# A graph network with routed attention: first score row moved ahead of the value product's last step, weight splits of the opening moved to two other engines, and three smaller moves

## The chip, the cores and the metric

One core of one Trainium2 chip runs the whole program in one launch. Times are microseconds on the device. A kernel is measured by the median of several executions, and one execution is also taken by the hardware profiler.

## The reference, cut to what matters

A tensor of 1250 rows by 512 features goes through a two-layer graph network and then through an attention block with a routed choice of experts.

```python
edge_index = jnp.stack([src, dst])                  # 41250 edges
x = x + gnn(layernorm(x), edge_index)
x = x + ffn(layernorm(x)[None])
...
def sage_conv(x, edge_index, W_l, b_l, W_r):
    agg = segment_sum(x[src], dst) / maximum(cnt, 1.0)[:, None]
    return agg @ W_l.T + b_l + x @ W_r.T
# gnn: sage_conv, relu, sage_conv
...
# ffn, 8 heads of 64 features
pooled = x.mean(axis=1)
h = gelu(pooled @ router_w1.T + router_b1)
route = softmax(h @ router_w2.T + router_b2)
idx_s, idx_t = argmax(route[:, :4]), argmax(route[:, 4:])
spatial_out = attention(ln(x), idx_s)               # one of 4 experts
temporal_out = causal_attention(ln(x), idx_t)       # one of 4 experts
fused = cross_attention(spatial_out, temporal_out)
x = x + fused
x = x + gelu(ln(x) @ mlp_w1.T + mlp_b1) @ mlp_w2.T + mlp_b2
```

## The kernel before, in words

The rows lie as NT = 10 tiles of P = 125, the features as KC = 4 blocks of 128. A product in float32 is made of three matmuls of rounded parts (high by high, high by low, low by high; the function `three`, L873 to L875). Weights come in "units" of 128 by 512. SP loads each into one of two buffers (`w_raw`), and GpSimd's `cut_unit` rounds it into `w_hi` (L670) and subtracts to get `w_lo` (L685), four slots for each. The semaphore `w_split` counts two for each unit, `w_used` gives the slots back.

There is no planner. Five engine programs (SP, GpSimd, TensorE, ScalarE, VectorE) are written out by hand, and each engine does its work in the order in which it stands there. An engine that waits holds up all that it has behind the wait.

**The opening** counts the edges into an adjacency matrix. It runs over NG = 83 groups of edges. For each group ScalarE and VectorE write one-hot tables (VectorE's are at L1957, L1960 and L1963; in slots 38, 41, 44, 47, 50 and so on, the list `ALONE`, VectorE makes all of them), TensorE multiplies them (`group`, L1112) into one of four banks, and VectorE adds the bank to the matrix two groups later (`add_group`). Between groups TensorE does parts of the first weight products: 40 slots hold the parts of `g1l`, and from slot 40 on 48 `piece` steps of three matmuls each (12 pieces of 4 steps) hold those of `g1r`. `piece_end` says in which slot a piece ends; ScalarE adds its bias (`plus_bias`, counted by `g.t`). The last group is followed by flags that say whether a rare case of the edge list has to be handled: each engine waits for them and loads them into registers (`value_load`, `passes`, `far_groups`). Then ScalarE copies the matrix to its operand form (L1636) and TensorE gathers the neighbours' rows with it (`gather_cols`, L1075), while VectorE works out the degrees.

**The router** sums the rows, and its small matmuls (L1317 and on) choose the experts. Two transposes of layer norm tiles (`turn`) are placed among them.

**An attention** (`KS_`, `KT_`, `KC_`) begins with the value product, `product_rows`. It goes through the ten row tiles in three blocks, 0 to 2, 3 to 5 and 6 to 9, and in each block the four feature steps are outside and the tiles inside. VectorE adds the bias row to each tile (`rows_bias`, L1876). After it `attend` goes through the score rows: TensorE multiplies queries by keys (`scores`, L1183 and L1184), VectorE takes the negated maximum (`greatest`, L2183), ScalarE the exponential (L1460), TensorE transposes (L1198), and the result is multiplied by the values (L1219). The scores of row n+1 come ahead of the transposes of row n. GpSimd rounds the heads of queries and keys (`cut_heads`, L787); `scores` waits for them by the semaphore `A.cut`.

**The closing** multiplies out the last attention (`closing_tile`), adds the residual, takes the layer norm and starts the MLP (`first_part`). GpSimd adds bias and residual rows beforehand (`residual_rows`, L723 and L726): rows 0 to `LATE_ROW` - 1 in the middle of the last attention, the rest after its last unit `uc`. It then splits the first MLP units. ScalarE's part is a list of `closing_root`, `closing_affine` and `closing_hi` calls for the tiles, written out one by one.

```python
eng.wait_ge(const_ok, 13)
cut_units(0, 8)
eng.wait_ge(deg.sum, 3)
cut_units(8, UNIT["qs"])
...
residual_rows(0, LATE_ROW)
...
residual_rows(LATE_ROW, NT)
```

Of the kernel before, what the change touches and what calls it, by code (L numbers as in the profile page):

```python
# [62 lines left out]
LATE_ROW = 6  # L63
EIGHT, LAST_TWO = slice(0, P * (NT - 2)), slice(P * (NT - 2), T)
ALONE = list(range(38, NG, 3))
PARTS = [(0, 120), (120, P)]
NQ = 4
# [20 lines left out]
def piece_end(n):  # L88

    return KC * NT + -(-(KC * n + KC) * (NG - 1 - KC * NT) // (KC * NPC)) - 1  # L90
# [166 lines left out]
def gnn_ffn_program(nc, x, src, dst, weights, qkv_bias, out_bias, row_bias, ln_cols, mlp_b1,  # L257
                    router_w1, router_w2, router_b1, router_b2, out):
    with ExitStack() as ctx:
# [386 lines left out]
        def _(eng):  # L646
# [172 lines left out]
            cut_units(0, 8)  # L819
            eng.wait_ge(deg.sum, 3)  # L820
            cut_units(8, UNIT["qs"])
# [48 lines left out]
        def _(eng):  # L870
# [137 lines left out]
            def product_rows(J, unit, X, free, n0=0, ready=None, k0=0, again=False, evicted=None,  # L1008
                             chunks=None, held_at=()):
# [49 lines left out]
            def gather_cols(nlo):  # L1059

                A = ag[0]
                for c, (lo, n) in enumerate(DCH):
                    for k in range(NT):
# [67 lines left out]
            def aggregate(nlo):  # L1131
# [154 lines left out]
            for g in range(NG):  # L1286
# [10 lines left out]
                done = [(g + d - KC * NT) * KC * NPC // (NG - 1 - KC * NT) for d in range(2)]  # L1297
                for n in range(done[0], min(done[1], KC * NPC)):
# [3 lines left out]
            far_groups(passes(eng))  # L1302
# [10 lines left out]
            ins.then_inc(r.tr, 1)  # L1313
            eng.wait_ge(r.in_, 32)
# [5 lines left out]
            turn(ln2, NT % 2, NT - 2)  # L1320
# [8 lines left out]
            product_rows(pj["v"], UNIT["vs"], X0, pj["v"].v, n0=0 * NT, evicted=(pj["qk"].a, 8), held_at=[(0, comp.ev, KC)])  # L1329
# [5 lines left out]
            product_rows(pj["v"], UNIT["vt"], X0, pj["v"].v, n0=1 * NT, evicted=(pj["qk"].a, 20))  # L1335
# [5 lines left out]
            product_rows(pj["v"], UNIT["vc"], X0, pj["v"].v, n0=2 * NT, evicted=(pj["qk"].a, 24))  # L1341
# [83 lines left out]
        def _(eng):  # L1425
# [173 lines left out]

            pieces = 0  # L1600
            eng.wait_ge(const_ok, 13)
            squares(0)
            for g in range(NG):
                if g + 1 < NG and g + 1 not in ALONE:
                    squares(g + 1)
                if g not in ALONE:
                    one_hots(g)
                for i in range(EARLY, NT + 1):
# [7 lines left out]
                while pieces < NPC and piece_end(pieces) < g - 1:  # L1616
                    plus_bias(pieces)
                    pieces += 1
            while pieces < NPC:
# [11 lines left out]
            for c, (lo, n) in enumerate(DCH):  # L1631
                for k in range(NT):
# [3 lines left out]
                    eng.activation(AC[s % 4][:, 0:n], AT[0:P, k, lo:lo + n], ACT.Copy).then_inc(G.hi, 1)  # L1636
# [825 lines left out]
```

## Time and profile before

| | |
|---|---|
| median of 3 runs | 1653.56 us (1649.48 to 1655.38) |
| profiled execution, own time | 1654.38 us |
| its span | 1652.6 us |
| mean granted clock of TensorE | 0.988 |
| busy, ScalarE | 862.6 us, 52% |
| busy, VectorE | 1072.9 us, 65% |
| busy, GpSimd | 885.3 us, 54% |
| chain that ended last | TensorE 83%, VectorE 8%, ScalarE 4%, GpSimd 3% |

PE is TensorE (PEld its weight loads, which overlap), DVE is VectorE, ACT is ScalarE, POOL is GpSimd and SP the engine that issues the loads. Times count from the start of the span. A bracket at the end of a timeline row is the engine's idle time just before that instruction and what ended it. A granted clock of 1.0 is TensorE's full speed. L12 is line 12 of the kernel before.

### The profile page before, as it was taken

To read this page: it belongs to the slowest core of one execution; us is meant where nothing else is said; L and a number is where in the kernel's file an instruction comes from. 1 tells how busy PE (TensorE), PEld (TensorE's weight loads), DVE (VectorE), ACT (ScalarE), POOL (GpSimd) and SP (SyncE) were. 2 spreads that over 40 slices of the span, in tenths; PEclk is the share of its full clock that TensorE was granted. 3 is DMA by queue.
4 is the path that set the end of the run, shared out by engine and by line. 5 is a ranking of instruction groups with operands and counts; after the bars stand their busy time and mean duration, and the time that the engine had idled before them with its cause. 6 is when DMAs were issued, how large, how long until landed. Compare 5 with 4: busy or idle time off the path is not lost.

```text
span 1652.6 us, 26369 instructions
## 1 busy us (share of the span) xinstructions
PE 1575.4 (95%) x9718; PEld 1370.3 (83%) x9718; DVE 1072.9 (65%) x1667; ACT 862.6 (52%) x1709; POOL 885.3 (54%) x765
## 2 busy tenths in 40 slices
PE   5889999799999999999999999999999999899998
PEld 3568877688899999988789998879999997778877
DVE  8997727731788888730388885158888888834333
ACT  5864313420788888731277872148888874401100
POOL 4020125135678787643668773367768698632431
PEclk9999999899999999999999999999999999999999
DMA  4000022333111112061233323301211220110112
GB/s 97 20 27 2 26 85 61 128 138 69 32 32 32 32 32 45 20 232 32 63 63 63 66 80 101 84 5 36 59 32 33 51 76 7 58 32 26 51 38 62
DMA packets 37053, 92.07 MB, mean 56 GB/s; under 512 B 6654, under 2 KB 8922, under 8 KB 36293
## 3 DMA queue, kind: packets, MB, share of 16 engines
q1 hardware_dynamic: 36930, 90.45, 20.2%
q8 instruction: 75, 1.23, 0.3%
q14 instruction: 48, 0.39, 0.1%
HBM read 45.86 MB, written 13.85 MB: 36 GB/s over the span
## 4 chain that ended last, share of the span: by engine, by line
PE 83%; DVE 8%; ACT 4%; POOL 3%; issue 2%; DVEq 1%; DMA 0%; SPq 0%; ACTq 0%; POOLq 0%
PE ps L1219 14%; PE ps L1198 13%; PE ps L873 11%; PE ps L874 11%; PE ps L875 11%; PE ps L1183 7%; PE ps L1184 7%; PE ps L1235 1%; ACT F L1460 1%; PE ps L1141 1%; PE ps L1142 1%; PE ps L1112 1%; PE ps L1075 1%; PE ps L1081 1%; ACT R L1477 1%
## 5 line engine op out<-in xcount | busy, mean ns | idle before, releaser
L2183 DVE TENSOR_REDUCE TB<-ps 125x1 f32<-125x1250 f32 (+4 forms) x240 | 299.5, 1262 | 110.5 <-PE ps L1184 88.2
L670 POOL TENSOR_TENSOR w_hi<-w_raw,zero 128x512 fp32r<-128x512 f32 x95 | 105.1, 1107 | 491.9 <-PE ps L875 296.5
L1460 ACT ACTIVATE F<-ps,TB 125x1250 f32<-125x1250 f32 (+4 forms) x240 | 275.8, 1156 | 90.0 <-DVE TB L2183 90.0
L1219 PE MATMUL ps<-R 125*128 125x252 f32 (+1 forms) x2080 | 288.9, 286 | 2.3 <-DVE F L2235 2.3
L2192 DVE TENSOR_TENSOR R<-ps,R 125x500 fp32r<-125x500 f32 (+3 forms) x482 | 275.0, 619 | 13.0 <-ACT R L1477 12.8
L1198 PE MATMUL ps<-ident,F 125*125 125x125 f32 x2040 | 259.9, 275 | 8.1 <-ACT F L1460 7.2
L1477 ACT ACTIVATE R<-ps 125x500 fp32r<-125x500 f32 (+3 forms) x482 | 235.2, 547 | 47.8 <-PE ps L1198 46.5
L1219 PEld LDWEIGHTS ps<-R 125*128 125x128 f32 x2080 | 256.1, 189 | 2.6 <-DVE R L2192 1.6
L1198 PEld LDWEIGHTS ps<-ident,F 125*125 125x125 f32 x2040 | 239.4, 189 | 11.6 <-ACT F L1460 11.1
L1183 PE MATMUL ps<-R 128*125 128x512 f32 (+5 forms) x624 | 227.0, 364 | 5.1 <-DVE R L2192 4.1
L873 PE MATMUL ps<-R,w_hi 128*128 128x512 f32 (+3 forms) x576 | 211.1, 367 | 9.5 <-DVE R L2137 4.0
L1184 PE MATMUL ps<-R 128*125 128x512 f32 (+5 forms) x624 | 211.1, 353 | 0.0
L874 PE MATMUL ps<-R,w_lo 128*128 128x512 f32 (+3 forms) x576 | 206.8, 359 | 0.0
L875 PE MATMUL ps<-R,w_hi 128*128 128x512 f32 (+3 forms) x576 | 206.7, 359 | 0.0
L873 PE MATMUL ps<-w_hi,R 128*125 128x512 f32 x440 | 179.1, 407 | 4.3 <-DVE R L2373 2.1
L874 PE MATMUL ps<-w_hi,R 128*125 128x512 f32 x440 | 174.9, 398 | 0.0
L875 PE MATMUL ps<-w_lo,R 128*125 128x512 f32 x440 | 174.6, 397 | 0.0
L1183 PEld LDWEIGHTS ps<-R 128*125 128x125 f32 x624 | 116.5, 187 | 34.8 <-DVE R L2192 15.1
L1876 DVE TENSOR_TENSOR F<-ps,brow 125x512 f32<-125x512 f32 x40 | 27.4, 692 | 178.2 <-PE ps L875 178.0
L670 POOL TENSOR_TENSOR R<-R,zero 128x1250 fp32r<-128x1250 f32 (+1 forms) x48 | 108.8, 2267 | 51.2 <-DMA R<-F 43.8
L873 PEld LDWEIGHTS ps<-R,w_hi 128*128 128x128 f32 x576 | 111.0, 193 | 27.8 <-DVE F L2379 3.7
L685 POOL TENSOR_TENSOR w_lo<-w_raw,w_hi 128x512 fp32r<-128x512 f32 x91 | 129.5, 1423 | 7.1
(232 smaller groups left out, 2590.7 us busy)
## 6 DMA issues: line engine op xcount, KB each, us to landing
R<-F SPq DMA_DIRECT2D x96, 312.5 KB, 5.2
w_raw<-in_weights SPq DMA_DIRECT2D x91, 256.0 KB, 2.6
F<-in_weights SPq DMA_DIRECT2D x3, 1024.0 KB, 9.4
zt_d<-F SPq DMA_DIRECT2D x1, 2500.0 KB, 17.1
F<-zt_d SPq DMA_DIRECT2D x1, 2500.0 KB, 9.2
xt_d<-F SPq DMA_DIRECT2D x4, 625.0 KB, 3.1
qc_d<-F SPq DMA_DIRECT2D x4, 625.0 KB, 6.3
F<-xt_d SPq DMA_DIRECT2D x1, 2500.0 KB, 10.1
```

Source lines behind the costliest of these rows:

```text
L670: return eng.tensor_tensor(to, a, zero[0:to.shape[0], :].to_broadcast(list(to.shape)), ALU.add)
L873: eng.matmul(to, ah, bh, start=first, stop=False)
L874: eng.matmul(to, al, bh, start=False, stop=False)
L875: return eng.matmul(to, ah, bl, start=False, stop=last)
L1183: eng.matmul(piece, QSH[b][:, P * i:P * i + P], keys, start=True, stop=False)
L1184: ins = eng.matmul(piece, QSL[b][:, P * i:P * i + P], keys, start=False, stop=not diagonal)
L1198: ins = eng.transpose(ps[0:P, 3 * (n % 2) + bank, P * (j - j0):P * (j - j0) + P], PW[0:P, n % 2, P * j:P * j + P], ident[0:P, 0:P])
L1219: ins = eng.matmul(ps[:, pair_bank(m), to:to + width], VS[h % 2][:, c, :], probs(K, m, p, offset, width), start=start and p == 0, stop=sto ...
L1460: ins = eng.activation(PW[0:P, n % 2, P * first:P * first + P * blocks], flat(n % 2)[0:P, at:at + P * blocks], ACT.Exp, bias=ngm[0:P, 2 * ...
L1477: eng.activation(to, ps[0:P, 3 * (n % 2) + bank, P * (lo - j0):P * (hi - j0)] .rearrange("p (c t) -> p c t", c=hi - lo), ACT.Copy).then_in ...
L2183: ins = eng.tensor_reduce(out=ngm[0:P, 2 * (n % 2) + part:2 * (n % 2) + part + 1], in_=flat(n % 2)[0:P, at:at + P * blocks], op=ALU.max, a ...
L2192: eng.tensor_tensor(probs_run(K, n, 1, part, lo, hi), ps[0:P, 3 * (n % 2) + bank, P * (lo - j0):P * (hi - j0)] .rearrange("p (c t) -> p c ...
```

## The change

A. **Scores.** The score row 0 of each attention leaves the start of `attend` and goes ahead of the last feature step of the value product's last block (`first_scores`). VectorE takes its maximum before the last four bias rows (`values_bias` in place of `rows_bias`).

B. **Units 0 to 7.** GpSimd doesn't split them any more. ScalarE rounds each (`unit_hi`) and VectorE subtracts (`unit_lo`), in the slots that `UNIT_ROUNDED` names; VectorE's part for the units 4 to 7 stands one slot later.

C. **Last piece.** The twelfth piece leaves the loop over groups and follows the last group and TensorE's register loads; the other eleven are spread over the same slots. Its bias is added after ScalarE's fourth copy for the gather, and VectorE's wait for all pieces moves behind them.

D. **Flags.** VectorE waits for the flags and loads them in slot 24.

E. **Router.** One transpose of `ln2` moves ahead of the wait for the router's input and column sums.

F. **Residual row.** `LATE_ROW` is 7 in place of 6.

G. **Closing.** `closing_root(8)` goes ahead of `closing_affine(6)`.

```diff
-LATE_ROW = 6
+LATE_ROW = 7
+UNIT_ROUNDED = {0: 0, 1: 1, 2: 2, 3: 3, 40: 4, 44: 5, 47: 6, 50: 7}
...
 def piece_end(n):
-    return KC * NT + -(-(KC * n + KC) * (NG - 1 - KC * NT) // (KC * NPC)) - 1
+    return KC * NT + -(-(KC * n + KC) * (NG - 1 - KC * NT) // (KC * (NPC - 1))) - 1
...
@@ gpsimd @@
-            cut_units(0, 8)
             eng.wait_ge(deg.sum, 3)
+            eng.wait_ge(w_split, 16)
             cut_units(8, UNIT["qs"])
...
@@ tensor @@
                     for k in range(KC):
+                        if scored is not None and hi == NT and k == KC - 1:
+                            first_scores(scored)
...
+                            if d == 0:
+                                eng.wait_ge(pj["g"].t, NPC)
...
+            def first_scores(K):
+                if K.causal:
+                    eng.wait_ge(unit_ok, 5)
+                eng.wait_ge(pj["v"].v, NT * K.turn + 5)
+                scores(K, 0)
...
             def attend(K):
-                if K.causal:
-                    eng.wait_ge(unit_ok, 1)
-                    eng.wait_ge(unit_ok, 5)
-                scores(K, 0)
...
             nlo = eng.value_load(flags[0:1, 0:1], min_val=0, max_val=1)
-            far_groups(passes(eng))
+            extra = passes(eng)
+            for k in range(KC):
+                piece(NPC - 1, k)
+            far_groups(extra)
             gather_cols(nlo)
...
+            turn(ln2, NT % 2, NT - 2)
             eng.wait_ge(r.in_, 32)
             eng.wait_ge(r.col, 1)
...
-            turn(ln2, NT % 2, NT - 2)
             eng.wait_ge(r.he, 1)
...
@@ scalar @@
+            def unit_hi(u):
+                eng.wait_ge(w_in[u % 2], 16 * (u // 2 + 1))
+                if u >= 4:
+                    eng.wait_ge(w_used, u - 3)
+                if u:
+                    eng.wait_ge(w_split, 2 * u)
+                eng.activation(w_hi[:, u % 4, :], w_raw[:, u % 2, :], ACT.Copy).then_inc(w_split, 1)
...
                 if g not in ALONE:
                     one_hots(g)
+                if g in UNIT_ROUNDED:
+                    unit_hi(UNIT_ROUNDED[g])
...
+                    if s == 3:
+                        plus_bias(NPC - 1)
...
+            closing_root(8)
             closing_affine(6)
-            closing_root(8)
...
@@ vector @@
+            def values_bias(K, row):
+                J, dst_, n0 = pj["v"], V, NT * K.turn
+                eng.wait_ge(row_in, 16 * row)
+                for i in range(NT):
+                    if i == NT - 4:
+                        greatest(K, 0)
                     row_bias(J, dst_, n0, i)
...
+            def unit_lo(u):
+                eng.wait_ge(w_split, 2 * u + 1)
+                eng.tensor_tensor(w_lo[:, u % 4, :], w_raw[:, u % 2, :], w_hi[:, u % 4, :].bitcast(F32), ALU.subtract
+                                  ).then_inc(w_split, 1)
...
                     one_hots(g)
+                if g < KC:
+                    unit_lo(g)
+                elif g - 1 in UNIT_ROUNDED and g > KC:
+                    unit_lo(UNIT_ROUNDED[g - 1])
                 if g >= LAG:
                     add_group(g - LAG)
...
+                if g == 24:
+                    eng.wait_ge(e.flags, 2)
+                    nlo = eng.value_load(flags[0:1, 0:1], min_val=0, max_val=1)
+                    extra = passes(eng)
...
-            eng.wait_ge(pj["g"].t, NPC)
-            eng.sem_inc(pj["g"].v, NPC)
             eng.wait_ge(at_added, NG)
-            eng.wait_ge(e.flags, 2)
-            nlo = eng.value_load(flags[0:1, 0:1], min_val=0, max_val=1)
-            far_groups(passes(eng))
+            far_groups(extra)
...
                     at_least_one(0)
+                    eng.wait_ge(pj["g"].t, NPC)
+                    eng.sem_inc(pj["g"].v, NPC)
                     inverse_degrees(0)
...
             def attend(K):
-                greatest(0)
                 for n in range(K.N + 3):
                     if n + 1 < K.N:
-                        greatest(n + 1)
+                        greatest(K, n + 1)
```

## Rows read from the trace of the kernel before

**Rows 1.** The page's part 1: busy us (share) and instructions of each engine.

```profile
PE 1575.4 (95%) x9718; PEld 1370.3 (83%) x9718; DVE 1072.9 (65%) x1667; ACT 862.6 (52%) x1709; POOL 885.3 (54%) x765
```

**Rows 2.** Stretches: length, busy us (count) of PE, PEld, DVE, ACT, POOL; clock; DMA.

```profile
60.00:80.00 20.00, 18.77 (x118) 12.45 (x117) 20.00 (x61) 18.63 (x51) 0.00 (x0) 1.00 0.01 1
100.00:120.00 20.00, 19.39 (x140) 15.54 (x139) 19.21 (x62) 15.62 (x44) 0.00 (x0) 1.00 0.01 1
```

**Rows 3.** VectorE by line and form, 0 to 145 us: busy, mean ns.

```profile
L1963 DVE TENSOR_TENSOR F<-TB 125x800 bf16<-125x800 bf16 x83 | 50.2, 605 | 0.0
...
L1957 DVE TENSOR_TENSOR F<-TB 125x256 bf16<-125x256 bf16 x83 | 29.0, 349 | 0.1
```

**Rows 4.** Timeline of VectorE, 98 to 136 us: start, duration, what.

```profile
98.23 0.28 DVE L1957 TENSOR_TENSOR F<-TB 125x256 bf16<-125x256 bf16 x1
98.43 0.56 DVE L1963 TENSOR_TENSOR F<-TB 125x800 bf16<-125x800 bf16 x1
...
134.96 0.57 DVE L1963 TENSOR_TENSOR F<-TB 125x800 bf16<-125x800 bf16 x1
```

**Rows 5.** Groups by line and form, GpSimd, 0 to 145 us.

```profile
L685 POOL TENSOR_TENSOR w_lo<-w_raw,w_hi 128x512 fp32r<-128x512 f32 x8 | 12.7, 1588 | 0.6
```

**Rows 6.** Chain that ended last, 136 to 142 us.

```profile
136.60 0.19 PE ps L873
...
137.19 0.29 issue
137.49 0.52 PE ps L1112 x4
...
138.53 0.31 DVEq L2028
...
140.75 0.56 ACT R L1636
```

**Rows 7.** Timeline of TensorE, 140 to 200 us.

```profile
141.35 1.76 PE L1075 MATMUL ps<-R 125*128 125x418 f32 x4 [3.37 <-ACT R L1636]
...
144.31 0.94 PE L1075 MATMUL ps<-R 125*128 125x418 f32 x4
```

**Rows 8.** Timelines of TensorE at the three attention starts.

```profile
410.09 0.39 PE L873 MATMUL ps<-w_hi,R 128*125 128x512 f32 x1
...
417.78 1.35 PE L1198 MATMUL ps<-ident,F 125*125 125x125 f32 x10 [1.90 <-ACT F L1460]
...
818.31 1.47 PE L1198 MATMUL ps<-ident,F 125*125 125x125 f32 x11 [1.81 <-ACT F L1460]
...
1092.72 2.03 PE L1198 MATMUL ps<-ident,F 125*125 125x125 f32 x10 [1.84 <-ACT F L1460]
```

**Rows 9.** Timeline of TensorE, 1366 to 1432 us.

```profile
1416.43 0.50 PE L873 MATMUL ps<-R,w_hi 128*128 128x512 f32 x1 [3.12 <-POOL w_lo L685]
```

**Rows 10.** Timeline of GpSimd, 1366 to 1432 us.

```profile
1380.61 1.04 POOL L670 TENSOR_TENSOR w_hi<-w_raw,zero 128x512 fp32r<-128x512 f32 x1 [3.51 <-PE ps L1235]
...
1387.21 2.24 POOL L723 TENSOR_SCALAR F<-F,mr 125x512 f32<-125x512 f32 x1
1389.53 1.30 POOL L726 TENSOR_TENSOR F<-F,brow 125x512 f32<-125x512 f32 x1
```

**Rows 11.** Timeline of VectorE, 290 to 328 us.

```profile
301.70 0.66 DVE L1920 TENSOR_TENSOR brow<-brow,TB 125x512 f32<-125x512 f32 x1
```

**Rows 12.** Instructions of line 1120.

```profile
L1120 PEldq COMPARE_BRANCH  x1: 252/252/252, 139.3 to 139.3; - x1
```

**Rows 13.** Timeline of GpSimd, 396 to 422 us.

```profile
406.96 2.40 POOL L787 TENSOR_TENSOR R<-R 128x1250 fp32r<-128x1250 f32 x1
```

**Rows 14.** Timeline of VectorE, 396 to 422 us.

```profile
410.98 2.80 DVE L1876 TENSOR_TENSOR F<-ps,brow 125x512 f32<-125x512 f32 x4 [8.36 <-PE ps L875]
```

**Rows 15.** Timeline of VectorE, 1366 to 1432 us.

```profile
1411.33 0.16 DVE L2325 RECIPROCAL sd<-sd 125x1 f32<-125x1 f32 x1 [1.11 <-ACT sd L1710]
```

**Rows 16.** Timeline of TensorE, 290 to 328 us.

```profile
308.80 1.84 PE L1317 MATMUL ps<-rt,w_raw 128*128 128x1 f32 x8 [0.36 <-ACT rt L1651]
```

More of the change, by code:

```diff
@@ L1008, in product_rows @@
             def product_rows(J, unit, X, free, n0=0, ready=None, k0=0, again=False, evicted=None,
-                             chunks=None, held_at=()):
+                             chunks=None, held_at=(), scored=None):
                 for lo, hi in BLOCKS:
                     for k in range(KC):
+                        if scored is not None and hi == NT and k == KC - 1:
+                            first_scores(scored)
                         if k == 0 and chunks is not None:
@@ L1296, in _ @@
                     continue
-                done = [(g + d - KC * NT) * KC * NPC // (NG - 1 - KC * NT) for d in range(2)]
-                for n in range(done[0], min(done[1], KC * NPC)):
+                done = [(g + d - KC * NT) * KC * (NPC - 1) // (NG - 1 - KC * NT) for d in range(2)]
+                for n in range(done[0], min(done[1], KC * (NPC - 1))):
                     piece(n // KC, n % KC)
@@ L1328, in _ @@
             product_cols(pj["qk"], UNIT["ks"], X0, pj["qk"].a, n0=4)
-            product_rows(pj["v"], UNIT["vs"], X0, pj["v"].v, n0=0 * NT, evicted=(pj["qk"].a, 8), held_at=[(0, comp.ev, KC)])
+            product_rows(pj["v"], UNIT["vs"], X0, pj["v"].v, n0=0 * NT, evicted=(pj["qk"].a, 8), held_at=[(0, comp.ev, KC)], scored=KS_)
             eng.wait_ge(pj["v"].v, 0 * NT + 8)
@@ L1334, in _ @@
             product_cols(pj["qk"], UNIT["kt"], X0, pj["qk"].a, n0=16)
-            product_rows(pj["v"], UNIT["vt"], X0, pj["v"].v, n0=1 * NT, evicted=(pj["qk"].a, 20))
+            product_rows(pj["v"], UNIT["vt"], X0, pj["v"].v, n0=1 * NT, evicted=(pj["qk"].a, 20), scored=KT_)
             eng.wait_ge(pj["v"].v, 1 * NT + 8)
@@ L1340, in _ @@
                          last=(pj["u"].v, 4))
-            product_rows(pj["v"], UNIT["vc"], X0, pj["v"].v, n0=2 * NT, evicted=(pj["qk"].a, 24))
+            product_rows(pj["v"], UNIT["vc"], X0, pj["v"].v, n0=2 * NT, evicted=(pj["qk"].a, 24), scored=KC_)
             eng.wait_ge(pj["v"].v, 2 * NT + 8)
@@ L1615, in _ @@
                     rows_hi(pj["g"], 0, i, i + 1, pair_bank)
-                while pieces < NPC and piece_end(pieces) < g - 1:
+                while pieces < NPC - 1 and piece_end(pieces) < g - 1:
                     plus_bias(pieces)
                     pieces += 1
-            while pieces < NPC:
+            while pieces < NPC - 1:
                 plus_bias(pieces)
@@ L1876, in row_bias, with greatest @@
                 eng.tensor_tensor(dst_[0:P, i, :], ps[0:P, at(i), :], brow[0:P, :], ALU.add).then_inc(J.v, 1)
+            def greatest(K, n):
+                eng.wait_ge(A.scores, K.super(n))
+                for part, (_, at, blocks, _) in enumerate(K.parts(n)):
+                    ins = eng.tensor_reduce(out=ngm[0:P, 2 * (n % 2) + part:2 * (n % 2) + part + 1],
+                                            in_=flat(n % 2)[0:P, at:at + P * blocks], op=ALU.max, axis=AX.X,
+                                            negate=True)
+                ins.then_inc(A.negmax, 1)
             def rows_bias(J, dst_, n0, row):
@@ L1881, in rows_bias @@
                 for i in range(NT):
+                    row_bias(J, dst_, n0, i)
+                eng.wait_ge(J.v, n0 + NT)
+                eng.sem_inc(row_free, 1)
+            def values_bias(K, row):
[4 more added lines that the diff above has]
+                        greatest(K, 0)
                     row_bias(J, dst_, n0, i)
@@ L2179, in attend @@
             def attend(K):
-                def greatest(n):
-                    eng.wait_ge(A.scores, K.super(n))
-                    for part, (_, at, blocks, _) in enumerate(K.parts(n)):
-                        ins = eng.tensor_reduce(out=ngm[0:P, 2 * (n % 2) + part:2 * (n % 2) + part + 1],
-                                                in_=flat(n % 2)[0:P, at:at + P * blocks], op=ALU.max, axis=AX.X,
-                                                negate=True)
-                    ins.then_inc(A.negmax, 1)
                 def probs_lo(n):
@@ L2293, in _ @@
                 sum_link(eng.tensor_reduce(out=bq_add[:, m:m + 1], in_=us_by, op=ALU.add, axis=AX.X))
-            rows_bias(pj["v"], V, 0 * NT, 2)
+            values_bias(KS_, 2)
             attend(KS_)
@@ L2302, in _ @@
             scaled_bias(48)
-            rows_bias(pj["v"], V, 1 * NT, 3)
+            values_bias(KT_, 3)
             attend(KT_)
@@ L2306, in _ @@
             out_val(pj["u"], UNIT["ut"], 0, residual=True)
-            rows_bias(pj["v"], V, 2 * NT, 4)
+            values_bias(KC_, 4)
             attend(KC_)
```

## The prediction

> **What bounds the kernel now.** The page's busy shares come first: TensorE is busy for 95% of the span [rows 1], so only stretches where it stands, runs at the lower clock or is fed too slowly can give time back. I looked for these in four places, the ones that the change touches.
>
> The opening (about 17 to 136 us) is read from the table by stretches: VectorE is busy 20.00 of 20 us, TensorE 18.77, GpSimd 0 [rows 2] (first stretch). VectorE paces it, one group after the other. Later VectorE is at 19.21 and TensorE at 19.39 [rows 2] (second stretch): nearly balanced. VectorE's work by form has two large one-hot groups of 83, mean 605 and 349 ns [rows 3]; undisturbed, the same forms take 0.56 and 0.28 [rows 4]. So something stretches a few of them, and the only other engine at work there beside these is GpSimd with the units' splits: the eight second halves alone are 12.7 us [rows 5].
>
> The end of the opening is read from the chain: a piece step of three matmuls (0.59, from 136.60), a drain of 0.29, the last group at 137.49, VectorE's register loads from 138.53, ScalarE's first copy at 140.75 [rows 6]. TensorE stood 3.37 us, and its next matmuls were slow: four in 1.76 us against 0.94 [rows 7].
>
> At each of the three attention starts TensorE stood 1.90, 1.81 and 1.84 us for the first exponentials [rows 8]. In the closing it stood 3.12 us for GpSimd's split [rows 9], and GpSimd itself had stood 3.51 us earlier, waiting for TensorE's last broadcast [rows 10].
>
> **The change, part by part.** Times are counted against the profiled execution's own 1654.38 us (span 1652.6 and 1.78 around it), which is 0.8 above the median of 1653.56.
>
> *Splits in the opening.* GpSimd's sixteen operations leave. What VectorE gets back: (605-560) x 83 = 3.7 and (349-280) x 83 = 5.7, in all 9.4 us [rows 3, 4]. What it takes on: eight subtractions of 512 columns, both inputs in SBUF. The nearest row is an addition of that size, 0.66 [rows 11]; rows shown overlap by 0.08 (98.23 to 98.43 is 0.20 for 0.28 [rows 4]), so 8 x 0.58 = 4.6. Net 4.8.
>
> By the Trainium skill (SBUF — State Buffer, section "Who interferes with whom") a VectorE instruction with two SBUF inputs contends with a GpSimd instruction that reads SBUF, and the later one blocks fully until the earlier ends. By that rule alone VectorE could have lost up to GpSimd's whole time, 12.7 us from the second halves, and the sum would be 1636; the rows' 9.4 says that GpSimd was the one to wait part of the time, and it is used.
>
> Against the 4.8: VectorE's subtraction waits for ScalarE's copy, and ScalarE's copy for VectorE's previous subtraction, in slots 0 to 3 with ScalarE's own one-hots ahead of it. ScalarE's copy of 418 columns takes 0.56 [rows 6], so one copy at 512 is below 0.7. If VectorE stood for one whole copy in each of eight slots, it would cost 5.6; if it never stood, nothing. From slot 40 on, ScalarE is ahead (three of the four slots are ones where VectorE makes its one-hots), so I count two waits of 0.6: 1.2. Behind a waiting subtraction stands VectorE's add of the group two slots back, and behind that add its PSUM bank, which TensorE wants four groups later: 0.6 does not reach that far. TensorE's first piece waits for unit 4, which VectorE ends one slot late, some 1.5 us; TensorE's slots are shorter from then on and it catches up. Units 6 and 7 are loaded by SP only when 4 and 5 are split, slots 41 and 45; the first piece that reads them is in slot 63.
>
> *Flags in slot 24.* Two register loads of 0.31 [rows 6] move from VectorE's tail into the loop. VectorE's sequencer already does one such load per group and the engine still shows 20.00 of 20 [rows 2]. Bounds 0 and 2.2 (138.53 to 140.75, all of the tail); I take 0.6, two loads.
>
> *Last piece behind the last group.* Four of 48 steps leave the loop: 4 x 0.59 = 2.4 of TensorE. VectorE's idle 0.79 of 20 us [rows 2] (second stretch) is waiting for TensorE's groups; I count 0.8. VectorE's last one-hot ended at 135.53 [rows 4], the last group came 1.96 later [rows 6]; now only two steps (1.2) stand between: 0.8 more. So the last group moves from 138.01 (its end) by 4.8 - 1.2 - 0.6 + 0.8 + 0.8 = 4.6 to 133.4. TensorE's own loads and branch then take as before, until 139.55 or 1.54 after the group [rows 12], and in between now stand the piece, 2.4, and its drain, 0.3: the gather begins at 137.65 instead of 141.35, 3.7 earlier. ScalarE's copies come before that, since their chain lost the loads too; TensorE becomes the last. The slow matmuls after the 3.37 us (1.2 GHz, the lower of the clock's two levels): eight started within 2.96 us (141.35 to 144.31 [rows 7]), where 2.4 GHz would take at most 2 x 0.94: 1.1 comes back if that level is kept. Ends 0 and 1.1; I take 1.1, since the new gap is cut in two. Opening: **4.8**, ends 1 and 9. VectorE's new wait for the last piece's bias (ahead of the first inverse degrees) is behind ScalarE's fourth copy, done 1.5 us before it is asked.
>
> *First scores ahead.* TensorE's last product step begins at 410.09 [rows 8] (first row); the scores need the first head's cut, which ends at 409.36 [rows 13]: free by 0.73. VectorE does the first maximum while TensorE does the last step, then four bias rows of 0.70 [rows 14]: two of them let the second scores in, as the product's drain ends. The exponentials are done before TensorE has finished the second scores, so the idle goes whole: 1.90 + 1.81 + 1.84 = 5.55 [rows 8]. What is late next: the last two bias rows, by 1.7 us, and with them GpSimd's cut of V, which the value matmuls ask for two score rows later. The third start's ten transposes took 2.03 against 1.35 in the first: 0.7 of lower clock. Ends 3 and 7; I take **6.2**.
>
> *Closing.* Row 6's two operations cost 2.24 + 1.30 = 3.54 [rows 10] and go into the 3.51 that GpSimd stood: free, at worst 0.9 late for the next split. Three rows stay behind it instead of four, so everything up to the first mlp unit is 3.54 earlier; TensorE stood 3.12 of it, and its floor is the transpose of row 8, which moves too: that row's root no longer stands behind four affines, and VectorE's wait of 1.11 [rows 15] goes. Taken **3.5**; below, 1.5 if VectorE's token subtractions of tiles 6 to 9 become last; above, 5 if the first mlp matmuls also keep the higher clock.
>
> *Router.* The transposes fill the 0.36 that TensorE waited for the column sums [rows 16], but the wait for gelu, until now covered by them, opens instead: 0, ends -0.4 and 0.4.
>
> Sum: 4.8 + 6.2 + 3.5 = 14.5. 1654.4 - 14.5 = 1639.9; less the 0.8, **1639**. The four places lie one after the other on TensorE's chain, so gains add.
>
> **Rivals.**
> 1. *All gaps close better than counted.* No wait on ScalarE, the clock never falls, closing at its upper end: 20 us, 1633. For it: each number above was taken below its upper end. Against: it needs all of them.
> 2. *The opening keeps its time.* Copy and subtraction go in lockstep on the engine that has no idle [rows 2], eight waits of 0.6 to 0.7 eat the 4.8: 9.7 left, 1643. For: each waits for the other. Against: ScalarE has slack from slot 40 on.
> 3. *Half of the attention gain is given back.* The second maximum waits behind the last two bias rows and the second exponentials come late: 3.1 lost, 1642. Against: ScalarE first has the first row's copies to do.
> 4. *Slower.* The first head's cut comes late and TensorE stands in the middle of the value product, where before the last step would have covered it. Slack is 0.73; each start loses x - 0.73 for a cut x later. Nothing is left of 14.5 from x = 5.6; at x = 8 it is 3 x 7.3 - 14.5 = 7.3 slower, 1661. Against: the cut hangs on evictions of the same TensorE stream and shifts with it.
> 5. *VectorE had lost more than its one-hots show.* If every second half of GpSimd's held VectorE up in full, 12.7 us come back [rows 5] and not 9.4: 3.3 more, 1636. For: the stretched one-hots lie where GpSimd works. Against: 9.4 is what the two forms show, and GpSimd's own operations are stretched too. This is the Trainium skill's rule above (SBUF — State Buffer, "Who interferes with whom"), taken without GpSimd's side of it.
>
> **How the numbers follow.** A measurement can tell 0.3%, 5 us, from no change. Forecast 0.48 (1636 to 1642), rival 1 0.20, rival 5 0.06, rival 2 0.12, rival 3 0.07, rival 4 0.03; the last 0.04 are mishaps that eat the gain, 0.03 of them down to within 5 us. Faster 0.94, same 0.03, slower 0.03. The range reaches over the forecast, most of rival 1 and rivals 2 and 3: 1631 to 1646.
>
> **What would show it.** Right: no GpSimd operations between 17 and 140 us; VectorE's 83 one-hots at 560 and 280 ns; last group near 133, gather near 137; transposes directly behind the second scores in all three attentions; the split ahead of the first mlp matmuls 3.5 us earlier against the last broadcast, TensorE's 3.12 mostly gone. Wrong: VectorE idle "by ScalarE w_hi" of over 3 us; TensorE waiting for GpSimd's cut within a value product; the gap before the gather still over 3 us; a total above 1646.

## The result, and the profile after

| | before | changed |
|---|---|---|
| median | 1654.47 us (4 runs, 1649.48 to 1658.24) | 1635.72 us (4 runs, 1632.39 to 1636.17) |
| ratio | | 0.9891, 95% interval 0.9869 to 0.9913 |
| span of the profiled execution | 1652.6 us | 1633.9 us |
| mean granted clock | 0.988 | 0.993 |

The kernel is 18 us faster where 14.5 were forecast. By the interval it is 14.4 to 21.7 us, so the times alone hardly tell 18 from 14.5. The spans of the two profiles differ by 18.7, and TensorE's own timeline says where. Each mark of the changed kernel is set against the same mark of before, and the differences of neighbouring marks are the gains of the stretches. Marks move between executions, too: three profiles of kernels with the opening of before have the last group at 136.81 to 137.49, four with the changed opening at 131.14 to 131.59, so the 6.35 us of the first stretch are 5.2 to 6.35.

Line numbers are those of the kernel profiled: in the changed one the group is L1117 (before L1112), the gather L1078 (L1075), `three` L874 to L876 (L873 to L875), the scores L1195 (L1183), the transposes L1210 (L1198), the one-hots L2000, L2003 and L2006 (L1957, L1960 and L1963); L2013 is `unit_lo`.

| stretch of TensorE's timeline, up to its mark | mark before | mark after | gain of the stretch | forecast |
|---|---|---|---|---|
| last group | 137.49 | 131.14 | 6.35 | 4.6 |
| third row of the gather's matmuls | 144.31 | 137.16 | 0.80 | 0.2 |
| router's first matmuls | 307.31 | 299.44 | 0.72 | 0 |
| last transposes of the third attention | 1369.39 | 1353.97 | 7.55 | 6.2 |
| first gelu of the MLP (ScalarE) | 1428.43 | 1409.58 | 3.43 | 3.5 |
| end of the span | 1652.6 | 1633.9 | -0.15 | 0 |

**Opening.** Part 1 of the page, then the two opening stretches again (they answer to [rows 1] and [rows 2]):

```profile
PE 1566.5 (96%) x9718; PEld 1362.1 (83%) x9718; DVE 1067.0 (65%) x1675; ACT 865.9 (53%) x1717; POOL 862.4 (53%) x749
```

```profile
60.00:80.00 20.00, 19.08 (x120) 12.79 (x118) 19.04 (x58) 18.31 (x51) 0.00 (x0) 1.00 0.01 2
100.00:120.00 20.00, 19.65 (x140) 15.36 (x139) 20.00 (x66) 15.40 (x44) 0.00 (x0) 1.00 0.03 12
```

VectorE is now full in the later stretch, where it had 0.79 us to spare. In the earlier one it stands 0.97 us, at the flags of slot 24 (66 to 67 us). Its groups by line and form, 0 to 145 us, beside [rows 3]:

```profile
L2006 DVE TENSOR_TENSOR F<-TB 125x800 bf16<-125x800 bf16 x83 | 46.9, 565 | 0.0
...
L2000 DVE TENSOR_TENSOR F<-TB 125x256 bf16<-125x256 bf16 x83 | 23.1, 279 | 0.7 <-PE ps L1117 0.5
...
L2013 DVE TENSOR_TENSOR w_lo<-w_raw,w_hi 128x512 fp32r<-128x512 f32 x8 | 5.5, 686 | 0.1
...
L2003 DVE TENSOR_TENSOR F<-TB 125x256 bf16<-125x256 bf16 x15 | 4.2, 280 | 0.0
```

The one-hots have the length that they had undisturbed. The eight subtractions took 0.686 us each and stood 0.1 us in all for ScalarE: there is no lockstep. TensorE at the end of the opening, which answers to [rows 6] and [rows 7]:

```profile
131.14 0.52 PE L1117 MATMUL ps<-F 125*128 125x200 bf16 x4
132.30 0.43 PE L874 MATMUL ps<-R,w_hi 128*128 128x416 f32 x1 [0.65 <-ACT F L1607]
...
135.54 1.02 PE L1078 MATMUL ps<-R 125*128 125x418 f32 x4 [0.73 <-ACT R L1657]
...
137.16 0.94 PE L1078 MATMUL ps<-R 125*128 125x418 f32 x4
```

The stand of 3.37 us is cut into 0.65 and 0.73 by the last piece, and the first two gather rows take 1.62 us in place of 2.96. The bracket of the 0.73 names ScalarE's copies, but they do not set its length: in the run with late flags, below, they begin 0.59 later and the stand is again 0.73.

**Attentions.** TensorE at the third start, beside the last of [rows 8]:

```profile
1072.57 0.40 PE L1195 MATMUL ps<-R 128*125 128x512 f32 x1
...
1076.84 0.47 PE L1195 MATMUL ps<-R 128*125 128x512 f32 x1 [0.15 <-PE ps L876]
...
1078.06 1.26 PE L1210 MATMUL ps<-ident,F 125*125 125x125 f32 x10
```

The first scores run from 1072.57, the second stand 0.15 for the drain, and the transposes follow without a stand. GpSimd's cut for the first head, on which the scores hang, came in time (GpSimd's timeline; it answers to [rows 13]):

```profile
1069.35 2.41 POOL L788 TENSOR_TENSOR R<-R 128x1250 fp32r<-128x1250 f32 x1
```

It ends at 1071.76, 0.8 us before it is asked for (0.75 and 0.80 at the first two starts). Rival 4 did not come about.

**Closing.** TensorE and VectorE at the start of the MLP:

```profile
1397.55 0.51 PE L874 MATMUL ps<-R,w_hi 128*128 128x512 f32 x1
...
1405.18 0.47 PE L874 MATMUL ps<-R,w_hi 128*128 128x512 f32 x1 [1.19 <-DVE R L2379]
```

```profile
1395.10 0.15 DVE L2371 RECIPROCAL sd<-sd 125x1 f32<-125x1 f32 x1
...
1400.40 6.32 DVE L2379 TENSOR_TENSOR R<-F,R 128x500 fp32r<-128x500 f32 x4
```

The stand of 3.12 [rows 9] and VectorE's of 1.11 [rows 15] are gone. A stand of 1.19 for VectorE's subtractions is new. What paid for it is the clock: stretches of 4.4 us from the first MLP matmul on, of before and of the changed kernel (the last three columns are granted clock, DMA share and GB/s):

```profile
1416.40:1420.80 4.40, 4.37 (x12) 3.36 (x13) 4.40 (x4) 0.82 (x2) 4.24 (x4) 0.62 0.27 70
```

```profile
1397.50:1401.90 4.40, 4.37 (x21) 3.41 (x21) 4.22 (x7) 4.37 (x13) 4.16 (x4) 1.00 0.30 81
```

At a granted clock of 0.62 in place of 1.00, 0.38 x 4.4 = 1.7 us were lost.

### The profile page after: what moved, and what is told of

Same layout as the page of the kernel before. It is cut to its first block, busy times and chain, and to the rows that moved or that the text cites. A ratio compares the mean times of both kernels' runs of the same rounds, so it can differ in the third digit from the quotient of the medians.

```text
span 1633.9 us, 26371 instructions
## 1 busy us (share of the span) xinstructions
PE 1566.5 (96%) x9718; PEld 1362.1 (83%) x9718; DVE 1067.0 (65%) x1675; ACT 865.9 (53%) x1717; POOL 862.4 (53%) x749
## 4 chain that ended last, share of the span: by engine, by line
PE 80%; DVE 12%; issue 3%; ACT 3%; POOL 2%; DVEq 1%; DMA 0%; SPq 0%; POOLq 0%; ACTq 0%
PE ps L1231 14%; PE ps L1210 13%; PE ps L874 11%; PE ps L875 11%; PE ps L876 11%; PE ps L1195 7%; PE ps L1196 7%; DVE F L2006 1%; PE ps L1247 1%; DVE F L2023 1%; PE ps L1146 1%; PE ps L1147 1%; ACT F L1470 1%; PE ps L1078 1%; PE ps L1084 1%
## 5 line engine op out<-in xcount | busy, mean ns | idle before, releaser
L671 POOL TENSOR_TENSOR w_hi<-w_raw,zero 128x512 fp32r<-128x512 f32 x87 | 97.8, 1125 | 506.1 <-PE ps L876 241.0
L1210 PE MATMUL ps<-ident,F 125*125 125x125 f32 x2040 | 258.6, 274 | 2.6 <-ACT F L1470 1.7
L1210 PEld LDWEIGHTS ps<-ident,F 125*125 125x125 f32 x2040 | 238.5, 189 | 5.4 <-ACT F L1470 4.9
L1195 PE MATMUL ps<-R 128*125 128x512 f32 (+5 forms) x624 | 226.0, 363 | 6.9 <-DVE R L2239 5.8
L874 PE MATMUL ps<-R,w_hi 128*128 128x512 f32 (+3 forms) x576 | 209.7, 364 | 9.6 <-DVE R L2192 4.0
L875 PE MATMUL ps<-R,w_lo 128*128 128x512 f32 (+3 forms) x576 | 205.0, 356 | 0.0
L876 PE MATMUL ps<-R,w_hi 128*128 128x512 f32 (+3 forms) x576 | 204.9, 356 | 0.0
L874 PE MATMUL ps<-w_hi,R 128*125 128x512 f32 x440 | 179.2, 407 | 4.1 <-DVE R L2419 2.1
L875 PE MATMUL ps<-w_hi,R 128*125 128x512 f32 x440 | 174.8, 397 | 0.0
L876 PE MATMUL ps<-w_lo,R 128*125 128x512 f32 x440 | 174.5, 397 | 0.0
L1195 PEld LDWEIGHTS ps<-R 128*125 128x125 f32 x624 | 115.8, 186 | 36.7 <-DVE R L2239 16.8
L874 PEld LDWEIGHTS ps<-R,w_hi 128*128 128x128 f32 x576 | 109.7, 190 | 28.8 <-DVE F L2425 3.7
L1196 PEld LDWEIGHTS ps<-R 128*125 128x125 f32 x624 | 116.8, 187 | 15.1
## 6 DMA issues: line engine op xcount, KB each, us to landing
F<-xt_d SPq DMA_DIRECT2D x1, 2500.0 KB, 10.1
```

The source lines that it names most:

```text
L671: return eng.tensor_tensor(to, a, zero[0:to.shape[0], :].to_broadcast(list(to.shape)), ALU.add)
L874: eng.matmul(to, ah, bh, start=first, stop=False)
L875: eng.matmul(to, al, bh, start=False, stop=False)
L876: return eng.matmul(to, ah, bl, start=False, stop=last)
L1195: eng.matmul(piece, QSH[b][:, P * i:P * i + P], keys, start=True, stop=False)
L1196: ins = eng.matmul(piece, QSL[b][:, P * i:P * i + P], keys, start=False, stop=not diagonal)
```

## The experiments

**One part at a time, on the kernel before.** The edits are those of the change, cut to a part each; the router's part (E) has no run of its own.

Units alone:

```diff
+UNIT_ROUNDED = {0: 0, 1: 1, 2: 2, 3: 3, 40: 4, 44: 5, 47: 6, 50: 7}
...
-            cut_units(0, 8)
...
+            eng.wait_ge(w_split, 16)
...
+                    unit_hi(UNIT_ROUNDED[g])
...
+                    unit_lo(UNIT_ROUNDED[g - 1])
```

> The kernel before with nothing but the move of the splits of units 0 to 7 to ScalarE and VectorE. My theory: VectorE sets the pace of the opening, so what it gets back there reaches the end whole: its one-hots at 0.56 and 0.28 us, eight subtractions of 0.69 in their place, the last one-hot 4.5 to 5.5 us earlier, and the total 4 to 5.5 us shorter. The gap before the gather stays above 3 us, with the slow matmuls behind it. Rival: TensorE's groups and pieces bound the second half, so that only 3 us or less come through and the rest shows as VectorE waiting for TensorE's groups.

Measured: ratio 0.9972 (0.9960 to 0.9984), 4.6 us, with 2.6 to 6.6 by the interval, which also leaves room for the rival's 3. The mark decides: the last group came 5.45 us earlier (132.04), and 4.8 against the earliest of the openings like before's. The gap before the gather stayed at 3.36. The theory held.

Scores alone:

```diff
+                        if scored is not None and hi == NT and k == KC - 1:
+                            first_scores(scored)
...
-                scores(K, 0)
...
-            rows_bias(pj["v"], V, 0 * NT, 2)
+            values_bias(KS_, 2)
```

> The kernel before with nothing but the first scores ahead of the last step of the value product. My theory: 7 to 7.5 us shorter, since the three stands of 1.90, 1.81 and 1.84 us go whole and with the third goes the lower clock behind it (granted clock 0.65 in the 4 us after it). Rival: the lower clock is a matter of the moment and not of the stand, it comes back in another place, and the gain is 5.5 to 6 us.

Measured: ratio 0.9964 (0.9952 to 0.9976), 6.0 us; from the router to the last transposes the profile gained 7.57 us, as the whole change did there (7.55). The interval holds the theory and the rival. The stretch speaks for the theory, though some 0.6 us of it is luck: the clock fell behind the 1.47 us stand at the end of the second attention in the profile of before and not in this one.

Closing alone:

```diff
-LATE_ROW = 6
+LATE_ROW = 7
...
+            closing_root(8)
             closing_affine(6)
-            closing_root(8)
```

> The kernel before with nothing but the seventh residual row put early and the ninth tile's root put ahead of the seventh tile's affine. My theory: 3.3 to 3.6 us shorter; GpSimd's split is 3.5 us earlier, TensorE's stand of 3.12 is gone, and a stand of about 1.2 for VectorE's subtractions stands in its place, paid by the clock that stays high. Rival: what shortened the closing is that everything ahead of it came earlier against the loads, and alone it is worth 2 us or less.

Measured: ratio 0.9978 (0.9966 to 0.9989), 3.6 us, with 1.8 to 5.6 by the interval, which does not shut out the rival's 2. The profile does: from the last transposes to the first gelu it is 54.85 us in place of 59.04, 4.2 shorter, of which 0.7 is lost again behind the gelu. The stand for VectorE's subtractions was 0.36 here and not the 1.2 expected, and the stand of the first MLP quarter 2.55 in place of 2.09.

Last piece and flags alone:

```diff
-            far_groups(passes(eng))
+            extra = passes(eng)
+            for k in range(KC):
+                piece(NPC - 1, k)
+            far_groups(extra)
...
+                if g == 24:
+                    eng.wait_ge(e.flags, 2)
```

> The kernel before with nothing but the last piece behind the last group and VectorE's flags loaded in slot 24; GpSimd still splits the units. My theory: the gap of 3.37 us before the gather is filled, the first eight gather matmuls take 1.6 us in place of 2.96, and the last group comes 1 us earlier: 1.5 to 2.5 us shorter in all. Rival: with VectorE still late, the piece that leaves the loop opens a wait of TensorE for VectorE there, and the total is within 1 us of before.

Measured: ratio 0.9993 (0.9979 to 1.0006), 1.2 us. The times leave both open. The profile shows what the theory asked for: the gap before the gather is 0.73, the last group 1.42 earlier (0.7 against the earliest of the openings like before's), the third gather row 2.68 earlier. The four parts sum to 15.4 us by their ratios, each uncertain by some 2 us, which fits parts that add.

**What GpSimd did to VectorE.** Two variants of the changed kernel give GpSimd one half of each split back.

```diff
+            for u in range(8):
+                eng.wait_ge(w_split, 2 * u + 1)
+                eng.tensor_tensor(w_lo[:, u % 4, :], w_raw[:, u % 2, :], w_hi[:, u % 4, :].bitcast(F32), ALU.subtract
+                                  ).then_inc(w_split, 1)
...
-                    unit_lo(g)
...
```

> The changed kernel, but the subtractions of units 0 to 7 are done by GpSimd again, behind ScalarE's rounding; VectorE has none of them. My theory, from VectorE's one-hots before (1.04, 1.35 and 1.41 us where GpSimd was at work, each ending 0.14 to 0.15 behind the end of a GpSimd operation): either kind of GpSimd operation holds up the VectorE operation that comes while it runs, some 0.6 us each, so eight of sixteen give back half of the 10 us; VectorE is rid of 8 x 0.61. Total within 1.5 us of the changed kernel. Rival: the subtraction, with its two inputs in SBUF, is the one that holds VectorE, and the rounding does not: then most of the 10 us come back, 3 to 5 us slower than the changed kernel.

Measured: 1635.65 us, ratio 0.9891 (0.9876 to 0.9906), the changed kernel's own. The rival fell: not all the loss comes from the subtractions.

```diff
...
+                hi_part(w_hi[:, u % 4, :], w_raw[:, u % 2, :]).then_inc(w_split, 1)
...
-                if g in UNIT_ROUNDED:
-                    unit_hi(UNIT_ROUNDED[g])
```

> The changed kernel, but the roundings of units 0 to 7 are done by GpSimd again, and VectorE subtracts. My theory: GpSimd's eight roundings hold VectorE up for some 0.6 us each, on top of the subtractions that it has anyway: 4 to 5 us slower than the changed kernel. Rival: roundings do not hold VectorE, its one-hots stay at 279 and 565 ns, and the total is within 1 us of the changed kernel.

Measured: 1639.83 us, ratio 0.9913 (0.9898 to 0.9929), 4 us slower; the intervals overlap, but the last group comes at 134.67, 3.1 to 3.5 us later than in the four profiles of the changed opening. Roundings hold VectorE, too. VectorE's groups of the first and of the second variant, 0 to 145 us:

```profile
L2009 DVE TENSOR_TENSOR F<-TB 125x800 bf16<-125x800 bf16 x83 | 47.8, 576 | 0.0
...
L2003 DVE TENSOR_TENSOR F<-TB 125x256 bf16<-125x256 bf16 x83 | 26.4, 319 | 0.7 <-PE ps L1120 0.5
```

```profile
L2005 DVE TENSOR_TENSOR F<-TB 125x256 bf16<-125x256 bf16 x83 | 25.0, 302 | 0.7 <-PE ps L1124 0.5
...
L2018 DVE TENSOR_TENSOR w_lo<-w_raw,w_hi 128x512 fp32r<-128x512 f32 x8 | 5.4, 681 | 0.9 <-POOL w_hi L671 0.9
```

With GpSimd subtracting, the one-hots are longer by 0.9 and 3.3 us in these two forms and by 1.1 in the third, 5.3 in all, and a layer norm operation (125x512, nine times) by 0.8 (634 ns in place of 546). These 6.1 stand against the 4.9 that VectorE's own subtractions cost: the last group is 0.6 to 1.1 us later (132.22), and in the times it is a draw, as the theory had it. With GpSimd rounding, the small form loses 1.9 us, two operations of 125x332 lose 0.9 (784 ns in place of 350), and VectorE stands 0.9 more for the rounding, on top of subtractions that it still has.

**Flags late.**

```diff
-                if g == 24:
-                    eng.wait_ge(e.flags, 2)
-                    nlo = eng.value_load(flags[0:1, 0:1], min_val=0, max_val=1)
-                    extra = passes(eng)
+            eng.wait_ge(e.flags, 2)
+            nlo = eng.value_load(flags[0:1, 0:1], min_val=0, max_val=1)
+            far_groups(passes(eng))
```

> The changed kernel, but VectorE loads the flags behind the last group again. My theory: the last group comes up to 0.6 us earlier, ScalarE's first copy comes 1.2 us later, which TensorE's piece covers but for 0.5: total within 1 us of the changed kernel. Rival: VectorE's tail is the last again, the gap before the gather grows by over 1 us and the lower clock comes back with it: 2.5 to 3 us slower.

Measured: 1634.32 us, ratio 0.9878 (0.9860 to 0.9895): no slower than the changed kernel, and not told apart from it. TensorE's timeline of it:

```profile
130.51 0.52 PE L1117 MATMUL ps<-F 125*128 125x200 bf16 x4
...
134.92 1.02 PE L1078 MATMUL ps<-R 125*128 125x418 f32 x4 [0.73 <-ACT R L1657]
```

The last group comes 0.63 earlier and the gather 0.62 earlier; the three profiles with late flags have the last group at 130.25 to 130.51, the four with early ones at 131.14 to 131.59. ScalarE's copies begin at 133.78 and not at 133.19, which the piece covers. Early flags cost the loop 0.6 us and gain nothing, once the piece stands behind the last group.

**Root late.**

```diff
-            closing_root(8)
             closing_affine(6)
+            closing_root(8)
```

> The changed kernel, but the ninth tile's root stands behind the seventh tile's affine again; the seventh residual row stays early. My theory: the residual row carries the closing's gain, and without the root VectorE waits some 1 us for it ahead of its ninth tile, of which TensorE, which stands for VectorE's tiles there, takes over most: 0.5 to 1.2 us slower than the changed kernel. Rival: the root carries it, 2 us slower or more.

Measured: 1635.82 us beside 1635.41 of the changed kernel on the same chip: not told apart by the times. In the profile VectorE stands 0.89 us for the root, and the stretch from the last transposes to the first gelu is 57.07 us in place of 55.61: 1.5 slower there, more than the theory's 1.2 and less than the rival's 2. In this profile the clock did not fall behind the 2.09 us stand of the first MLP quarter, where it fell in the changed kernel's, and that gave 1.6 back further on. The root is worth something in its stretch; the total does not show it.

**The changed kernel again.** No edit.

> The changed kernel itself, as the mark for the runs beside it. My theory: 1633 to 1637 us; where its profile differs from the first one, it differs in whole falls of the clock behind TensorE's stands, not in the stands. Rival: the stands differ themselves.

Measured: 1635.41 us (1634.81 to 1635.89), ratio 0.9898 (0.9882 to 0.9914). The same stand of TensorE, in the first profile and in this one, and the granted clock of the stretch around it in each:

```profile
170.25 1.30 PE L1078 MATMUL ps<-R 125*128 125x416 f32 x4 [1.92 <-DVE F L2111]
```

```profile
168.00:178.00 10.00, 8.08 (x35) 7.59 (x34) 9.25 (x12) 3.09 (x6) 0.00 (x0) 0.83 0.02 5
```

```profile
170.33 0.99 PE L1078 MATMUL ps<-R 125*128 125x416 f32 x4 [1.92 <-DVE F L2111]
```

```profile
168.00:178.00 10.00, 8.08 (x44) 7.72 (x43) 9.93 (x14) 4.19 (x8) 0.00 (x0) 1.00 0.02 5
```

Equal stands, 1.92 us, and the clock fell behind one and not behind the other. From the third gather row to the last the first profile takes 49.05 us, the second 47.50: the fall cost 1.55. The other long stands agree within 0.2 us, as the theory had it; the fall behind the 3.99 us ahead of the router came in both, but 0.8 us costlier in the second.

**Two stands more.**

```diff
                     if c == 1 and k == 8:
+                        at_least_one(2)
                         inverse_degrees(1)
-                        at_least_one(2)
...
-                        else:
-                            rows_added(5 * m - 10, 5 * m - 5)
+                        elif m == 2:
+                            rows_added(0, 5)
...
                 if isinstance(q, int):
+                    rows_added(5, NT)
                     eng.wait_ge(pj["m2"].a, 2 * NT)
```

> The changed kernel with two more stands taken away, both by order on VectorE alone: the third maximum of the degrees goes ahead of the second reciprocal (TensorE stood 1.92 us for it), and the second half of the row additions goes behind the fourth block of the first MLP quarter (TensorE stood 2.09 us). My theory: both stands go whole, 4 us, and with each the lower clock behind it (granted clock 0.50 to 0.87 for some 3 to 5 us in the changed kernel's profile): 5 to 7 us shorter. Rival: the clock falls in other places in their stead, and the gain is 4 us or less.

Measured: 1629.69 us, ratio 0.9850 (0.9834 to 0.9867), some 6 us below the changed kernel. TensorE's timeline has neither stand any more, and the clock stays high in both places; in this profile it fell in another (behind the 1.47 us at the end of the second attention), so that its span is 4.1 us shorter and the median 6. The theory's size is reached by the medians; in the profile, with its fall in another place, the gain is the rival's 4 us.

**Stands gone and flags late**, the edits of the two runs of these names together.

> The changed kernel with the two stands taken away and VectorE's flags loaded behind the last group again. My theory: 0.6 us shorter than with the stands alone, 1628 to 1630 us. Rival: no shorter, since the flags' time comes back ahead of the gather.

Measured: 1629.38 us, ratio 0.9856 (0.9839 to 0.9873): the times do not tell it from the stands alone. The last group is 0.75 us earlier than in the changed kernel.

**Split held.** On top of these:

```diff
+            eng.wait_ge(sp["m"].lo, NT - EARLY_ROWS)
             cut_unit(UNIT["mlp"] + 3, 3)
```

> The one with both stands gone and the flags late, and GpSimd's split of the fourth MLP unit waits for VectorE's last subtraction of the closing. My theory: VectorE's four subtractions (6.32 us for four in the changed kernel) go 1 us faster without a GpSimd operation beside the last of them, TensorE's stand of 1.2 for them shrinks, and the total is 0.5 to 1.2 us shorter than without the hold. Rival: the fourth unit then comes late for the first MLP quarter, and a stand of TensorE for GpSimd opens there: 1 us slower.

Measured: 1626.76 us, ratio 0.9848 (0.9834 to 0.9861), the shortest median of all, but its interval overlaps those of the two runs before it. TensorE and VectorE in the closing:

```profile
1400.12 0.48 PE L875 MATMUL ps<-R,w_hi 128*128 128x512 f32 x1 [0.35 <-DVE R L2378]
```

```profile
1396.18 4.38 DVE L2378 TENSOR_TENSOR R<-F,R 128x500 fp32r<-128x500 f32 x4
```

Four subtractions take 4.38 us, where they took 6.32 with the split beside them, and TensorE's stand falls from 1.19 to 0.35. From the last transposes to the first gelu it is 54.81 us in place of 55.68 without the hold: 0.9 shorter, as expected. That the hold is what shortened the stretch is not shown: two profiles without it, of the closing alone and of GpSimd rounding, take 54.85 and 54.80 us there, with 5.23 and 5.24 us for the four subtractions and a stand of 0.36. The median fell by more, 2.6, which is within what the falls of the clock move.

## Where the prediction held, and which terms were off

The direction and the places held: the opening, the attentions and the closing gain, the parts add, and none of the signs named for "wrong" is seen. The sum was 4 us short; the measured 1635.72 lies just below the forecast's own 1636 to 1642, between it and rival 1. Of rival 1's three conditions one came about, no wait on ScalarE; the clock still fell, in the gather and in the MLP, and the closing gave 3.43 and not 5. Step by step:

- *Splits.* "In all 9.4 us" was 10.1: 3.3 and 5.9 by the two forms, and 0.9 by a third, the fifteen one-hots of line 1960 (339 ns before, 280 after), that the sum left out. The subtractions cost 8 x 0.61 = 4.9 where 4.6 were counted.
- *"I count two waits of 0.6."* This term failed: 0.1 was measured. ScalarE's copy stood ahead of VectorE in every slot. Rival 2, which made eight waits of it, fell with it.
- *Flags.* "I take 0.6" was 0.63 at the last group, though VectorE itself lost more: it stood 0.97 us in slot 24 and not at all there with the flags late. That it also bought nothing was not seen: the prediction let ScalarE's copies gain by it, though by its own working TensorE was the last there.
- *Last piece.* The group followed VectorE's last one-hot after 0.66 us (130.48 to 131.14) in place of 1.96: 1.3, where 0.8 was counted. The gather began 3.9 us after the group's end, 4.25 were forecast, and by other terms: 0.65 ahead of the piece where 1.54 were counted, 2.5 for the piece, 0.73 behind it where 0.3 were counted. The clock gave back 1.34, 1.1 were taken.
- *Scores.* The three stands went whole, 5.55, and the clock at the third start gave 0.7, as counted: 3.99 us from the first transposes to the second (1092.72 to 1096.71), 3.25 now, with a new stand of 0.57 in it. What the term left out are the stands ahead of the scores behind each value product, 0.30, 0.41 and 0.30 us before, 0 to 0.15 now: 0.7. Another 0.6 is luck: behind the same stand of 1.47 us at the end of the second attention the clock fell in the profile of before and not in the changed kernel's, and from there to the third transposes, without the stands named, TensorE took 88.20 us and then 87.63. Rival 3's wait for the last bias rows is at most 0.15. At the second start a fall of the clock went, too, and gained nothing: two stands of 0.95 for VectorE's parts of the probabilities came in its stead, and from the first transposes to the stand at the attention's end TensorE takes 184.49 us where it took 184.07. Some 0.4 of the 7.55, between the router and the second start, is not assigned.
- *Closing.* 3.43 beside 3.5, but not by the step as it was put: the lower bound's mechanism (VectorE's subtractions become last, 1.19) and the upper bound's (the clock, 1.7) both came and cancelled. That the sum comes out near 3.5 is luck.
- *Router.* The 0.36 went, and a stand of 0.41 for gelu came: 0, as counted.
- *0.72 us between the gather and the router* were in no step. A stand of 1.08 for ScalarE at 264.76 is 0.30 now; why is open.

*Rival 5* named 1636, which is what was measured, but its reason fell: VectorE got back 10.1, not 12.7. The 10 us are no matter of one execution: in the three other profiles where GpSimd does both halves of these splits, the stretched rows of VectorE's one-hots and layer norm add up to 10.2 or 10.3, in other shares of the forms. Rows of before of VectorE and of GpSimd, not shown above, tell how the two hold each other:

```profile
17.87 0.56 DVE L1963 TENSOR_TENSOR F<-TB 125x800 bf16<-125x800 bf16 x1
18.35 1.35 DVE L1957 TENSOR_TENSOR F<-TB 125x256 bf16<-125x256 bf16 x1
19.62 1.41 DVE L1963 TENSOR_TENSOR F<-TB 125x800 bf16<-125x800 bf16 x1
20.95 0.68 DVE L1788 BATCH_NORM_STATS2 stats<-F 125x6 f32<-125x512 f32 x1
```

```profile
17.87 1.68 POOL L685 TENSOR_TENSOR w_lo<-w_raw,w_hi 128x512 fp32r<-128x512 f32 x1
19.51 1.08 POOL L670 TENSOR_TENSOR w_hi<-w_raw,zero 128x512 fp32r<-128x512 f32 x1
```

And rows of the variant with GpSimd subtracting, of VectorE and of GpSimd:

```profile
18.06 1.64 DVE L2009 TENSOR_TENSOR F<-TB 125x800 bf16<-125x800 bf16 x1
...
22.83 0.35 DVE L2026 TENSOR_TENSOR F<-ps,F 125x200 f32 x1
23.10 1.09 DVE L2003 TENSOR_TENSOR F<-TB 125x256 bf16<-125x256 bf16 x1
```

```profile
18.01 1.26 POOL L822 TENSOR_TENSOR w_lo<-w_raw,w_hi 128x512 fp32r<-128x512 f32 x1 [7.40 <-ACT w_hi L1620]
...
22.64 1.40 POOL L822 TENSOR_TENSOR w_lo<-w_raw,w_hi 128x512 fp32r<-128x512 f32 x1 [1.29 <-ACT w_hi L1620]
```

Where both begin at 17.87, VectorE keeps its 0.56 us and GpSimd takes 1.68; where GpSimd begins first, at 18.01, it takes 1.26 and VectorE's same form 1.64. The held operation then runs its own length: it ends 0.43 us behind GpSimd's row in the large form (19.70 and 19.27) and 0.15 in the small one (19.70 and 19.55), 0.13 less than it takes undisturbed. The expectations' "0.14 to 0.15" was true of the small form alone. The addition from PSUM at 22.83 runs beside GpSimd and keeps its 0.35. By the Trainium skill (SBUF — State Buffer, section "Who interferes with whom") VectorE with two inputs in SBUF and a GpSimd operation that reads SBUF shut each other out, and the order of issue decides who waits; the traces agree, with 1.64 against 0.56 us for the one and 1.68 against 1.26 for the other. So the loss of the engine that sets the pace is neither the whole overlap nor nothing; its stretched rows say what it is.

## What to carry to other kernels

Read a contention's price from the stretched rows of every form on the engine that paces the stretch, small forms included, and set against it the work that this engine takes on: here 10.1 us against 4.9. When a stand of TensorE is filled, ask which engine is last next: here the early flags gained nothing, since the piece that filled the stand was longer than what they took away. When an interval of the times is wider than the part in question, the marks of one engine's timeline tell the parts apart, where the totals cannot, as far as a mark agrees between executions of the same code.

## What the runs showed of the hardware that was not expected

Behind stands of TensorE of nearly one length the granted clock fell to its lower level in some executions and not in others. In the fourteen profiles it fell behind the 3.99 us ahead of the router fourteen times out of fourteen and behind 3.1 to 3.4 us eight times out of eight; behind the 2.1 us of the first MLP quarter seven times out of nine; behind the 1.8 to 2.0 us in the gather two times out of eleven; at the three attention starts (1.90, 1.81, 1.84 us) none, four and three times out of four; behind the 1.47 us at the end of the second attention six times out of fourteen. Behind the 1.2 to 2.2 us in the router, where the clock had been low shortly before (0.62 to 0.77 in the 4 us ahead of them), it fell in none of fourteen.

A fall cost 1.55 us in the gather. Behind the 1.47 us it cost 2.0 (to the third transposes 89.80 us with it, 87.78 without, both without a stand there); in the profile of before it was 0.6. Falls go with the scatter of one kernel's times. Of 51 executions of the kernel before that were timed beside the runs, the 13 with a mean granted clock of 0.990 or more took 1649.4 to 1652.7 us, median 1650.3; the 38 with a lower one took 1651.3 to 1657.9, median 1654.7. That single falls make up most of the scatter is argued, since only one execution of each kernel is profiled. A stand that is taken away is worth its length and, by chance, a fall.
